# Second projection as three half-precision products in a two-layer graph attention kernel

**Profile.** The page is one execution under the profiler, slowest core; times in us unless marked ns, Lnnn a source line. Parts: engine busy times, 40 slices in busy tenths (PEclk is TensorE's granted clock), DMA queues, the critical chain, the costliest instruction groups (busy, mean ns, idle before and its releaser), DMA issues.

```text
span 922.7 us, 25892 instructions
## 1 busy us (share of the span) xinstructions
PE 807.2 (87%) x9409; PEld 748.2 (81%) x9409; DVE 753.3 (82%) x1759; ACT 477.7 (52%) x1553; POOL 197.7 (21%) x199
## 2 busy tenths in 40 slices
PE   1568978999989997999989997999989999999772
PEld 1467977998889986998889986999879998998661
DVE  3498849798988988889898987889898989995473
ACT  1825765766447652675537652575538653553200
POOL 0001200220503123130413214130322214101122
PEclk9879999999999999999999999899999999999887
DMA  5433222512155123422144132432145131302112
GB/s 193 143 110 121 71 93 92 165 56 105 52 163 166 31 93 116 167 84 106 41 145 163 35 110 87 170 120 93 42 132 184 37 110 58 99 2 73 43 52 67
DMA packets 46749, 92.06 MB, mean 100 GB/s; under 512 B 5712, under 2 KB 32016, under 8 KB 45584
## 3 DMA queue, kind: packets, MB, share of 16 engines
q1 hardware_dynamic: 46608, 90.23, 29.4%
HBM read 73.27 MB, written 8.55 MB: 89 GB/s over the span
## 4 chain that ended last, share of the span: by engine, by line
PE 38%; DVE 31%; issue 12%; ACT 7%; DMA 6%; POOL 3%; SPq 1%; DVEq 0%; ACTq 0%; POOLq 0%
DVE p L796 11%; PE acc L522 9%; PE acc L524 8%; PE acc L523 8%; PE proj_ps L487 5%; DVE v L934 3%; DMA adj<-in_adj_dram 3%; DVE v L944 3%; POOL rstd L742 2%; PE proj_ps L464 2%; PE htr_ps L473 2%; ACT v L666 2%; PE misc_ps L464 2%; DVE p L804 2%; DVE hT L817 2%
## 5 line engine op out<-in xcount | busy, mean ns | idle before, releaser
L522 PE MATMUL acc<-v,p 128*128 128x129 f16 (+1 forms) x2560 | 511.7, 234 | 21.2 <-DVE p L796 12.9
L524 PE MATMUL acc<-v,p 128*128 128x129 f16 (+1 forms) x2560 | 510.8, 232 | 0.0
L523 PE MATMUL acc<-v,p 128*128 128x129 f16 (+1 forms) x2560 | 510.7, 232 | 0.0
L796 DVE SCALAR_TENSOR_TENSOR p<-G,ug,mask 128x1024 f32<-128x1024 f32 x256 | 327.0, 1280 | 8.2 <-issue 5.5
L522 PEld LDWEIGHTS acc<-v,p 128*128 128x128 f16 x2560 | 254.1, 99 | 31.7 <-issue 22.6
L523 PEld LDWEIGHTS acc<-v,p 128*128 128x128 f16 x2560 | 253.7, 99 | 14.9
L524 PEld LDWEIGHTS acc<-v,p 128*128 128x128 f16 x2560 | 252.1, 98 | 7.4
L613 ACT ACTIVATE z<-acc,rden 128x128 f32<-128x128 f32 x256 | 93.7, 367 | 133.9 <-DVE rden L809 132.4
L748 POOL TENSOR_SCALAR_AFFINE_SELECT mask<-mask 128x128 int8<-128x128 int8 x64 | 72.4, 1132 | 363.2 <-DVE mask L789 363.2
L487 PE MATMUL proj_ps<-w,hT 128*128 128x258 f32 x512 | 122.8, 382 | 7.3 <-ACT raw L684 6.0
L742 POOL TENSOR_TENSOR rstd<-rstd,halfpow 128x1 f32<-128x1 f32 x64 | 63.8, 997 | 293.7 <-DVE rstd L841 293.7
(11 more groups left out here) (97 smaller groups left out, 874.7 us busy)
## 6 DMA issues: line engine op xcount, KB each, us to landing
adj<-in_adj_dram SPq DMA_DIRECT2D x64, 512.0 KB, 4.2
G<-g_rows SPq DMA_DIRECT2D x40, 512.0 KB, 4.2
x_t<-in_x_dram SPq DMA_DIRECT2D x64, 128.0 KB, 4.8
mask<-mask SPq DMA_DIRECT2D x8, 1024.0 KB, 5.7
y<-in_x_dram SPq DMA_DIRECT2D x64, 128.0 KB, 2.9
out_dram<-y SPq DMA_DIRECT2D x64, 128.0 KB, 1.7
hT<-in_L_gnn_W_dram SPq DMA_DIRECT2D x2, 256.0 KB, 3.2
w<-in_L_gnn_W_dram SPq DMA_DIRECT2D x1, 512.0 KB, 7.9
```

The costliest lines, as they stand in the source:

```text
L522: nc.tensor.matmul(dst, p_hi, v_lo, start=(s == 0), stop=False)
L523: nc.tensor.matmul(dst, p_hi, v_hi, start=False, stop=False)
L524: return nc.tensor.matmul(dst, p_lo, v_hi, start=False, stop=(s == T - 1))
L796: nc.vector.scalar_tensor_tensor(out=p[:, (par + u) % 2, s, :], in0=G1[:, u % 2, :], scalar=ug1[:, par, 0, s * H + u:s * H + u + 1], in1=m ...
```

**Starting point.**

| quantity | value |
|---|---|
| time, median of 3 runs (range) | 926.08 us (925.37 to 930.87) |
| profiled execution: time, span | 924.61 us, 922.7 us |
| TensorE busy | 807.2 us (87%) |
| TensorE weight loads busy | 748.2 us (81%) |
| VectorE busy | 753.3 us (82%) |
| ScalarE busy | 477.7 us (52%) |
| GpSimd busy | 197.7 us (21%) |
| chain that ended last, by engine | TensorE 38%, VectorE 31%, issue 12%, ScalarE 7%, DMA 6% |
| mean granted TensorE clock | 0.963 |

**Reference program.**

```python
def gat_layer(x, mask, W, a_src, a_dst, bias, concat):
    xl = (x @ W).reshape(B, N, H, F)
    asrc = jnp.einsum('bnhf,hf->bnh', xl, a_src)
    adst = jnp.einsum('bnhf,hf->bnh', xl, a_dst)
    e = jax.nn.leaky_relu(asrc[:, :, None, :] + adst[:, None, :, :], 0.2)
    e = jnp.where(mask[..., None], e, -1e9)
    attn = jax.nn.softmax(e, axis=1)
    out = jnp.einsum('bsdh,bshf->bdhf', attn, xl)
    return (out.reshape(B, N, H * F) if concat else out.mean(axis=2)) + bias

mask = (adj > 0) | jnp.eye(N, dtype=bool)[None]
h = jax.nn.elu(gat_layer(x, mask, W1, att_src1, att_dst1, b1, concat=True))   # H=4, F=128
h = gat_layer(h, mask, W2, att_src2, att_dst2, b2, concat=False)              # h @ W2: 512 -> 256
return layernorm(x + h)                                                       # x: 8 x 1024 x 256 fp32
```

**Change tried.** In the pass that is executed, the fp32 `hT` becomes a pair of half-precision tensors in the same storage: `elu` writes fp32 in place, ScalarE rounds it, scaled, to a high part, and VectorE subtracts that to get a low part. `w2` is split in the same manner once, at the start. `project2` does three half-precision matmuls for each of the four chunks (high by low, high by high, low by high). The range checks at the end also look at the first bias and the second weight matrix. The diff is cut to its core; semaphores, buffers and the order of parameter loads are left out.

```diff
...
 G_FLOOR = -0.85
 HI_FACTOR = 1.0 - 2.0 ** -11 - 2.0 ** -20
 VSCALE = 256.0
+HSCALE = 128.0
+W2SCALE = 1024.0
+SPLIT_PARAMETER = 60.0
 EPS = 1e-5
 XR = 4
 UNITS = 5
...
         v1 = sb("v1", [P, T, H, VW])
         v2 = sb("v2", [P, T, V2W])
 
+        hTs = hT[:].rearrange("p h n -> p (h n)").bitcast(F16).rearrange("p (h k n) -> p h k n", h=H, k=2)
+        w2s = w2[:].rearrange("p c v -> p (c v)").bitcast(F16).rearrange("p (c k v) -> p c k v", c=FC, k=2)
+        w2_whole = raw2[:].rearrange("p t v -> p (t v)")[:, 3 * D:3 * D + FC * V2W].rearrange("p (c v) -> p c v", c=FC)
         w1_whole = hT[:].rearrange("p h n -> p (h n)")[:, 0:KC * (HF + NA)].rearrange("p (c n) -> p c n", c=KC)
         att2 = raw2[:].rearrange("p t v -> p (t v)")
         v1s = v1[:].rearrange("p t h v -> p (t h v)").bitcast(F16).rearrange("p (t h k v) -> p t h k v", t=T, h=H, k=2)
...
                 engine.sem_inc(held, 1)
 
             reach = SPLIT_RANGE if split else RANGE
+            unit2 = 1.0 / (HSCALE * W2SCALE) if split else 1.0
 
             def has(i):
...
                     nc.tensor.transpose(htr_ps[:, (m % GB) * P:(m % GB + 1) * P], z0[:, m % 4, :], ident[:]).then_inc(htr_done, 1)
 
                 def project2(i, n):
-                    if split and n == 0 and first(i, 1):
+                    if n == 0 and first(i, 1):
                         pe.wait_ge(w2_ready, 1)
                     if n % GB == 0:
                         pe.wait_ge(hT_ready, i * GROUPS + ((H - 1) * T + n) // GB + 1)
...
                         pe.wait_ge(v1_raw, (i + 2) * T)
                     else:
                         pe.wait_ge(v2_raw, i * T)
+                    block = slice(n * P, (n + 1) * P)
                     for c in range(FC):
-                        last = nc.tensor.matmul(proj_ps[:, 0:V2W], hT[:, c, n * P:(n + 1) * P], w2[:, c, :],
-                                                start=(c == 0), stop=(c == FC - 1))
+                        if not split:
+                            last = nc.tensor.matmul(proj_ps[:, 0:V2W], hT[:, c, block], w2[:, c, :],
+                                                    start=(c == 0), stop=(c == FC - 1))
+                            continue
+                        for k, (h_part, w_part) in enumerate(((0, 1), (0, 0), (1, 0))):
+                            last = nc.tensor.matmul(proj_ps[:, 0:V2W], hTs[:, c, h_part, block], w2s[:, c, w_part, :],
+                                                    start=(c == 0 and k == 0), stop=(c == FC - 1 and k == 2))
                     last.then_inc(proj2_done, 1)
 
                 def turn_amax1(i):
...
                     act.wait_ge(t_ready, i * GROUPS + g + 1)
                     nc.scalar.activation(e[:], e[:], ACT.Exp, scale=-1.0).then_inc(e_ready, 1)
 
+                def high_part_h(i, g):
+                    q, part = g * GB // T, g % (T // GB)
+                    act.wait_ge(h_ready, i * GROUPS + g + 1)
+                    if g == 0 and not first(i, 1):
+                        act.wait_ge(proj2_done, i * T)
+                    nc.scalar.mul(hTs[:, q, 0, part * GB * P:(part + 1) * GB * P], z[:], HSCALE).then_inc(h_high, 1)
+
                 def high_part_xT(b, n, i):
 
                     act.wait_ge(xtr_done, b * T + n + 1)
...
                     if n == 0 and not first(i, 1):
                         act.wait_ge(v2_ready, i * T)
                     if split:
-                        nc.scalar.activation(squares[:, 0:D], proj_ps[:, 0:D], ACT.Square, accum_out=norms[:, 2, n:n + 1])
-                    nc.scalar.mul(raw2[:, n, :], proj_ps[:, 0:V2W], VSCALE).then_inc(v2_raw, 1)
+                        nc.scalar.activation(squares[:, 0:D], proj_ps[:, 0:D], ACT.Square, scale=unit2,
+                                             accum_out=norms[:, 2, n:n + 1])
+                    nc.scalar.mul(raw2[:, n, :], proj_ps[:, 0:V2W], unit2 * VSCALE).then_inc(v2_raw, 1)
 
                 def body(i, par):
                     l1, l2, nxt = has(i)
...
                             nc.scalar.copy(grow1[:], misc_ps[0:H * T, 2 * P:3 * P]).then_inc(grow1_ready, 1)
                         if l1 and L in elu_slot:
                             elu_exp(i, elu_slot.index(L))
+                        if split and l1 and L - 1 in elu_slot:
+                            high_part_h(i, elu_slot.index(L - 1))
                         for n in range(T):
                             if nxt and L == proj1_slot(i, n)[0] + 1:
                                 take_norms1(i + 1, n, i)
...
 
                     q, part = g * GB // T, g % (T // GB)
                     dve.wait_ge(e_ready, i * GROUPS + g + 1)
+                    if split:
+                        nc.vector.scalar_tensor_tensor(out=z[:], in0=e[:], scalar=-1.0, in1=z[:],
+                                                       op0=ALU.add, op1=ALU.max).then_inc(h_ready, 1)
+                        return
                     if g == 0 and not first(i, 1):
                         dve.wait_ge(proj2_done, i * T)
                     nc.vector.scalar_tensor_tensor(out=hT[:, q, part * GB * P:(part + 1) * GB * P], in0=e[:], scalar=-1.0,
                                                    in1=z[:], op0=ALU.add, op1=ALU.max).then_inc(hT_ready, 1)
+
+                def low_part_h(i, g):
+                    q, part = g * GB // T, g % (T // GB)
+                    cols = slice(part * GB * P, (part + 1) * GB * P)
+                    dve.wait_ge(h_high, i * GROUPS + g + 1)
+                    nc.vector.scalar_tensor_tensor(out=hTs[:, q, 1, cols], in0=z[:], scalar=HSCALE, in1=hTs[:, q, 0, cols],
+                                                   op0=ALU.mult, op1=ALU.subtract).then_inc(hT_ready, 1)
 
                 def invert2(i, d):
                     q = (i - 1) * T + d + 1
...
                             decide()
                         if l1 and u < H and L - 1 in elu_slot:
                             elu(i, elu_slot.index(L - 1))
+                        if split and l1 and u == H and L - 1 in elu_slot:
+                            low_part_h(i, elu_slot.index(L - 1))
+                        if split and l1 and u < H and L - 2 in elu_slot:
+                            low_part_h(i, elu_slot.index(L - 2))
                         if l2 and 1 <= L - S1 <= T:
                             invert2(i, L - S1 - 1)
                         for n in range(T):
...
                     dve.wait_ge(product_ready, len(folds))
 
                 def fold2():
-                    dve.wait_ge(params2_loaded, 16 * 5)
-                    fold([(w2[:, c, 0:D], att2[:, g * D:(g + 1) * D], w2[:, c, D + g:D + g + 1], 1.0 / VSCALE)
+                    dve.wait_ge(params2_loaded, 16 * (5 if split else 3))
+                    w = w2_whole if split else w2[:]
+                    fold([(w[:, c, 0:D], att2[:, g * D:(g + 1) * D], w[:, c, D + g:D + g + 1], 1.0 / VSCALE)
                           for c in range(FC) for g in range(2)], att2[:, 2 * D:3 * D], fold2_product)
+                    if split:
+                        nc.vector.tensor_scalar(w2s[:, :, 0, :], w, W2SCALE, None, ALU.mult).then_inc(w2_high, 1)
+                        for k, op in enumerate((ALU.max, ALU.min)):
+                            nc.vector.tensor_reduce(parameters[:, k, 0:1], bias1[:], AX.X, op).then_inc(parameters_taken, 1)
+                            nc.vector.tensor_reduce(parameters[:, k, 1:2], w.rearrange("p c v -> p (c v)"), AX.X,
+                                                    op).then_inc(parameters_taken, 1)
+                        dve.wait_ge(w2_high, 1)
+                        nc.vector.scalar_tensor_tensor(out=w2s[:, :, 1, :], in0=w, scalar=W2SCALE, in1=w2s[:, :, 0, :],
+                                                       op0=ALU.mult, op1=ALU.subtract).then_inc(w2_high, 1)
+                        dve.wait_ge(w2_high, 2)
                     nc.vector.memset(rden2[:], 0.0).then_inc(w2_ready, 1)
                     dve.wait_ge(w2_ready, 1)
...
                     dve.wait_ge(bounds2_taken, 5 * B + 2)
                     least = bounds[:, 1:3, :].rearrange("p k l -> p (k l)")
                     nc.vector.tensor_scalar(least, least, -1.0, None, ALU.mult).then_inc(bounds_ready, 1)
+                    dve.wait_ge(parameters_taken, 4)
+                    nc.vector.tensor_scalar(parameters[:, 1, :], parameters[:, 1, :], -1.0, None, ALU.mult).then_inc(parameters_turned, 1)
+                    dve.wait_ge(parameters_turned, 1)
+                    nc.vector.tensor_scalar(within[:, 6:10], parameters[:].rearrange("p k l -> p (k l)"), SPLIT_PARAMETER, None,
+                                            ALU.is_le).then_inc(compared, 1)
                     dve.wait_ge(bounds_ready, 1)
                     for k, limit in enumerate((SPLIT_LARGE, -SPLIT_SMALL, SPLIT_SPREAD)):
                         nc.vector.tensor_scalar(within[:, 2 * k:2 * k + 2], bounds[:, k, :], limit, None,
```

(21 more changed lines are left out.)

**Outcome.** Run time went up by 7.1%.

The changed kernel took 990.75 us (median of 4 runs, 985.27 to 994.79) against 925.73 us for the kernel before (4 runs, 921.0 to 930.87): ratio 1.071, 95% interval 1.0674 to 1.0746, or 65 us slower. The forecast was 940 us, in a range of 918 to 960.

A forecast was written before the change was run, and what follows sets the result against it. It took TensorE and VectorE as close to full where the change acts. A net +1.5 us a batch, 12 us in eight, plus about 4 us for splitting weights gave 926 + 16 = 942; it predicted 940 us, 8 in 10 between 918 and 960.

The forecast's parts named there:

- The price of the products: In the projection on TensorE: twelve half-precision matmuls cost about 1.45 us a block, against 1.92 us for fp32.
- The volume on VectorE: Eight low parts a batch, 5.4 us of work: two in the projection stretch cost 1.4 us, six in aggregation 3 us.
- The weight split: Splitting the weights into half-precision parts, once per run: about 4 us.
- Half a microsecond for the new handshake: ScalarE's eight high parts a batch each wait for VectorE and are then waited for by it: 0.5 us a batch.
- A quicker projection can shorten such early holes by 2 to 3 us a batch: In the projection stretch, less TensorE time shortens VectorE's early idle gaps, a gain of 2 to 3 us a batch.
- The hole of 2.48 us in VectorE: VectorE's longest idle gap in the projection stretch, 2.48 us, ended by ScalarE's value parts, behind its projection copy.
- The sum: Net of gains and costs over the kernel: about +1.5 us a batch, 12 us in eight, plus about 4 us once.
- The way to the other side: Added VectorE work fits into holes, the shorter projection comes through whole in most batches: near 905 us; faster by over 1%: 0.17.

**Why the prediction was wrong.**

The main cause is the extra work of splitting the ELU output. It falls on VectorE, which had been full in the last ten aggregation slots (16.76 of 17.05 us) and had few holes elsewhere, and on the order between ScalarE and VectorE, which had slack only as it was. With the half-precision products alone (ELU writes the high part itself, no low part is made, and the third product reads the high part again) the kernel took 921.1 us, 4.1 us less than before. VectorE's 64 low-part instructions put back on top of that, without ScalarE, cost 36.1 us. ScalarE's high part put back alone, behind its wait for ELU, cost 31.6 us. 921.1 + 36.1 + 31.6 makes 988.8 us; the changed kernel took 990.75 us. So near a match is in part chance: the spans of the profiled executions add up to 982.6 us in the same way, for 993.0, and in the first three projection slots the two additions together cost 2.2 us a turn more than the sum of the two.

- **The price of the products**, an estimate from rows of the kernel before, was right: twelve half-precision matmuls were estimated at 1.45 us a block and take 1.49 (95.5 us in 64 blocks), for 1.92 in fp32. The Trainium skill's page "FP8 and Floating Point Precision", under "TensorE Precision Notes", counts four passes for true fp32. Four passes to three make an estimate of 1.33 by that page; the trace shows 1.29.
- **The volume on VectorE** was right: 3 us a batch in the aggregation and 1.4 in the projection, 4.4 in all, were counted; 36.1 us in eight batches are 4.5. In this sum is also the projection's own wait for the low part, which the forecast didn't name: the first three projection slots grew by 2.1 us for two low parts of 0.68. Where VectorE had been full, in the last ten aggregation slots, the stretch grew by the two instructions in it (1.33 us for two of 0.68).
- **The weight split** was right: 4 us were counted, 4.4 measured.
- **"Half a microsecond for the new handshake"** is the step that failed: ScalarE rounds the high part behind a wait for VectorE's ELU, and VectorE then waits for ScalarE. With the high part put back alone it was 3.9 us a batch (31.6 in eight). The forecast looked at the two engines of the handshake and not at what stands behind it in ScalarE's program: the rounding of the next batch's input x, for which VectorE's next instruction waits (54.1 us of such waits in the changed kernel, 34.8 before), and the copy that starts the load of the attention row (11.5 us of waiting for it in the weights of layer 1, 2.5 before). ScalarE's time alone is not the point: the same 64 instructions without the wait cost 0.7 us, the wait without them 11.4 us, and both in a row 31.6 us. Why the pair costs 20 us more than the wait stays open in part. The profiled executions, the fastest of the pair's four and the slowest of the wait's ten, show 13 of them: 5.9 lie in the first turn's projection, which ran at a granted clock of 0.70 with the pair and of 1.00 with the wait, and most of the rest in slots 8 to 22 (38.33 us a turn for 37.29). The first is hardly a matter of order, as the instructions without the wait had it as well (0.69).
- **"A quicker projection can shorten such early holes by 2 to 3 us a batch"** was too high. With nothing added, 8.5 us reached the end (4.1 and the 4.4 of the weight split), about 1.1 a batch, of 27.3 us that TensorE saved. The hole of 2.48 us in VectorE that the forecast had read was still 2.06 us in the same place with the products alone, shorter by what one block saves: the three ELU instructions, 1.9 us on ScalarE, stand between its projection copy and the value parts that end the hole. The first three projection slots became 0.84 us shorter and the rest 0.58 us, since VectorE's chain there stayed (18.81 us for 19.39). Then 0.74 us were given back in the first slots of the next turn, where TensorE ran at a lower clock (below). In the changed kernel the projection stretch got longer, as the projection must now wait for the low part.
- **The sum** did not follow from its terms. A gain of 2 to 3 us and costs of 1.4, 3 and 0.5 us make +1.9 to +2.9 us a batch and not +1.5; with 4 us for the weights that is 945 to 953 us, still far below the 990.75 measured.

With the measured terms put in (-1.1, +4.5 and +3.9 us a batch, +4.4 once) the sum is 63 us, against 65 measured. The way to the other side, in which the added VectorE work fits into holes, happened nowhere but in part in slots 8 to 22, where four low parts of 2.7 us lengthened the stretch by 1.3.

**What to carry to other kernels.**

Before a step is put between two engines, list what each of them has to do behind that step in its own program: a wait costs what it holds up there, and that can be far more than the instruction itself (here 31.6 us for instructions that cost 0.7, within the spread, when they waited for nobody). Work that is saved on one engine and paid on another is to be priced by the stretch in which it falls: 27.3 us less on TensorE were worth 8.5, and 39.6 us more on VectorE cost 36.1. When such a step is moved later, look at the buffer that it then holds longer: with ScalarE's high part and VectorE's low part of six of the eight groups one slot later, the kernel took 975.2 us, 15.5 less than the change, and ScalarE now waited 45.0 us for the buffer that the low part reads.

**What the runs showed of the hardware that had not been expected.**

A wait of TensorE can be paid twice. After the changed kernel's projection had waited 2.29 us for the low part, the granted clock was about half for some 4 us. In the 3.3 us up to the end of that wait TensorE had been busy for 1.05. Windows of 2 us of the changed kernel around that wait (length, busy us by engine, then the clock):

```profile
582.20:584.20 2.00, 1.05 (x10) 0.72 (x7) 0.61 (x1) 1.87 (x6) 0.00 (x0) 1.00 1.04 281
584.20:586.20 2.00, 0.67 (x6) 0.60 (x7) 2.00 (x6) 0.00 (x0) 0.00 (x0) 1.00 0.99 354
586.20:588.20 2.00, 2.00 (x14) 1.53 (x12) 1.73 (x4) 0.97 (x5) 0.00 (x0) 0.63 0.78 328
588.20:590.20 2.00, 2.00 (x12) 1.38 (x11) 0.78 (x3) 1.19 (x5) 0.00 (x0) 0.51 0.07 25
```

Behind the projection, the matmuls of layer 2's aggregation follow each other by 0.21 us there, and by 0.11 us as soon as the clock is back (timeline of TensorE):

```profile
585.53 1.66 PE L483 MATMUL proj_ps<-w,hT 128*128 128x258 f16 x12 [2.29 <-DVE hT L834]
...
588.06 0.42 PE L520 MATMUL acc<-v,p 128*128 128x257 f16 x1
588.27 0.42 PE L518 MATMUL acc<-v,p 128*128 128x257 f16 x1
...
590.29 0.27 PE L519 MATMUL acc<-v,p 128*128 128x257 f16 x1
590.40 0.27 PE L520 MATMUL acc<-v,p 128*128 128x257 f16 x1
```

That is the lower level of the clock, 1.2 of 2.4 GHz. It also ate a part of the gain of the products alone: with a shorter projection TensorE is done earlier and stands still longer before the next turn, 4.17 us for 3.07 in the turn shown. These windows of that kernel show it.

```profile
463.86:466.86 3.00, 1.72 (x27) 1.53 (x27) 2.71 (x10) 0.00 (x0) 1.28 (x2) 1.00 0.13 44
466.86:468.86 2.00, 0.00 (x0) 0.00 (x0) 1.15 (x5) 0.00 (x0) 0.55 (x1) 1.00 0.19 66
468.86:470.86 2.00, 0.87 (x8) 0.87 (x9) 2.00 (x4) 0.37 (x1) 0.00 (x0) 0.65 0.39 119
470.86:472.86 2.00, 2.00 (x20) 1.84 (x17) 1.78 (x4) 0.37 (x1) 0.00 (x0) 0.50 0.74 215
```

In the kernel before, the same place of the same turn kept the full clock (1.00), and its slots 1 to 8 took 11.53 us, against 12.51 us with the products alone. Not every turn differs so much: over the five middle turns the clock of these slots was 0.81 to 1.00 before and 0.79 to 0.88 with the products alone.
